# The residual carried in the rows of a mixture-of-experts dispatch, added when a job's result is scaled

**Profiler page.** The page is one execution under the profiler, slowest core; times in us unless marked ns, Lnnn a source line. Parts: engine busy times, 40 slices in busy tenths (PEclk is TensorE's granted clock), DMA queues, the critical chain, the costliest instruction groups (busy, mean ns, idle before and its releaser), DMA issues.

```text
span 298.1 us, 8902 instructions
## 1 busy us (share of the span) xinstructions
PE 256.0 (86%) x2900; PEld 186.7 (63%) x2901; DVE 194.6 (65%) x790; ACT 162.0 (54%) x345; POOL 130.0 (44%) x183
## 2 busy tenths in 40 slices
PE   7799999999989999999999998413799999999600
PEld 2768787878768878788877764311266666666400
DVE  1647877888898888888988966655045445445406
ACT  2334865677556577567658563210377677777300
POOL 5032321231255455384375353785035565555610
PEclk9899999999989999999999999755899999999965
DMA  7994000000000000000000000113222232221048
GB/s 212 307 421 158 26 3 2 2 3 2 2 13 20 11 9 21 11 31 3 11 29 12 11 20 9 32 36 109 64 59 69 72 86 70 80 73 53 25 154 269
DMA packets 18324, 19.40 MB, mean 65 GB/s; under 512 B 3038, under 2 KB 15073, under 8 KB 17904
## 3 DMA queue, kind: packets, MB, share of 16 engines
q1 hardware_dynamic: 13840, 12.60, 14.1%
q0 software_dynamic: 2272, 4.27, 4.6%
q10 hardware_dynamic: 2176, 2.05, 2.1%
HBM read 12.59 MB, written 6.78 MB: 65 GB/s over the span
## 4 chain that ended last, share of the span: by engine, by line
PE 71%; issue 9%; DMA 6%; POOL 5%; DVE 5%; ACT 2%; SPq 0%; ACTq 0%; POOLq 0%; DVEq 0%
PE quad L431 27%; PE sw_bank L431 11%; PE ko_bank L431 10%; PE few_bank L431 7%; PE turn_bank L431 5%; POOL slots L1412 3%; PE quad L512 3%; DMA y_all<-results 2%; DMA wq_sb<-in_wq 2%; PE ko_bank L728 2%; PE quad L715 2%; PE sw_bank L728 1%; PE turn_bank L442 1%; POOL rstd L1356 1%; PE few_bank L550 1%
## 5 line engine op out<-in xcount | busy, mean ns | idle before, releaser
L1356 POOL TENSOR_TENSOR rstd<-var,cst 128x1 f32<-128x1 f32 (+1 forms) x32 | 25.7, 803 | 94.2 <-DVE var L1040 65.8
L1454 POOL DMA_INDIRECT results<-y_sb,meta x39 | 38.0, 975 | 37.7 <-issue 20.7
L431 PE MATMUL quad<-guT_sb,gT_sb 128*128 x78 | 40.5, 601 | 0.6 <-issue 0.3
L1316 DVE TENSOR_TENSOR hid<-jsilu,quad 128x256 f32<-128x256 f32 x39 | 16.4, 421 | 35.2 <-ACT jsilu L891 32.6
L1412 POOL DMA_INDIRECT slots<-pay,slot_i x32 | 33.1, 1035 | 8.9 <-issue 6.9
L903 ACT ACTIVATE gT_sb<-quad,small_sb 128x128 f32<-128x128 f32 x39 | 17.8, 457 | 19.1 <-PE quad L715 17.4
L891 ACT ACTIVATE jsilu<-quad,g_sb 128x256 f32<-128x256 f32 x39 | 18.5, 475 | 16.2 <-PE quad L431 16.2
L832 ACT ACTIVATE etanh<-quad,xscale 128x1024 f32<-128x1024 f32 x16 | 17.8, 1114 | 3.5 <-PE quad L431 3.4
L431 PEld LDWEIGHTS sw_bank<-wo_sb,oT_sb 128*128 128x128 f32 x128 | 15.5, 191 | 6.4 <-issue 5.3
L784 ACT ACTIVATE v_sb<-quad 128x512 f32<-128x512 f32 x16 | 9.6, 598 | 18.1 <-PE quad L431 18.1
L431 PE MATMUL sw_bank<-wo_sb,oT_sb 128*128 128x128 f32 x128 | 18.5, 288 | 0.5 <-ACT oT_sb L784 0.5
(11 more groups left out here) (141 smaller groups left out, 617.7 us busy)
## 6 DMA issues: line engine op xcount, KB each, us to landing
g_sb<-slots SPq DMA_DIRECT2D x39, 66.0 KB, 1.9
guT_sb<-in_guT SPq DMA_DIRECT2D x1, 2048.0 KB, 12.4
ctxT_all<-in_ctxT SPq DMA_DIRECT2D x1, 1024.0 KB, 10.6
downT_sb<-in_downT SPq DMA_DIRECT2D x1, 1024.0 KB, 14.5
y_all<-results SPq DMA_DIRECT2D x3, 256.0 KB, 4.6
y_all<-results ACTq DMA_DIRECT2D x3, 256.0 KB, 5.3
out_y<-res_all SPq DMA_DIRECT2D x3, 256.0 KB, 2.8
slots<-tail_sb SPq DMA_DIRECT2D x11, 66.0 KB
```

The costliest lines, as they stand in the source:

```text
L431: return pe.matmul(o, lhsT=l, rhs=r, start=start, stop=stop, **kw)
L1316: nc.vector.tensor_tensor(hid[k][:, :], jsilu[k][:, :], gu_ps[k][:, F:2 * F], ALU.mult).then_inc(hid_ready, 1)
L1356: nc.gpsimd.tensor_tensor(dst, src, half[:, 0:dst.shape[1]], ALU.pow).then_inc(semaphore, 1)
L1454: nc.gpsimd.indirect_dma_start(results, bass.IndirectOffsetOnAxis(meta[kk][:, 1:2].bitcast(I32), 0), y_sb[kk][:, :], None, bounds_check=TO ...
```

**Timings so far.**

- median of three runs: 305.62 us
- the three runs: 306.55, 305.62, 297.84 us
- the profiled execution: time, span of its trace: 299.9 us, 298.1 us
- mean granted TensorE clock in it: 0.933
- busy share: TensorE, VectorE, ScalarE, GpSimd: 86%, 65%, 54%, 44%
- chain that ended last, by engine: TensorE 71%, issue 9%, DMA 6%, GpSimd 5%, VectorE 5%, ScalarE 2%
- jobs' loads `g_sb<-slots`: 39 of 66 KB, median 1.9 us to landing
- loads of the results `y_all<-results`: 256 KB parts, median 4.6 us (SyncE's queue) and 5.3 us (ScalarE's)

**Computes.**

```python
x = x + attn(layernorm(x))
x = x + xattn(layernorm(x), ctx, mask)
xhat = layernorm(x)
xf = layernorm(xhat) * gamma + beta            # (2048, 128)
probs = softmax(clip(xf @ router_w.T))         # 8 experts
topk_p, topk_i = top_k(probs, 2)               # dense_gate: topk_p at topk_i
for e in range(8):
    xe = xf * dense_gate[:, e:e+1]
    gate, up = split(xe @ gate_up_w[e].T)      # 256 each
    out += (silu(gate) * up) @ down_w[e].T
result = x + xhat + out
```

**Change tried.** The rows grow from 132 to 260 floats. GpSimd writes the sum of the residual into the row of a token's first expert (the row of its second holds zeros there), so nothing is put aside in `res_all`. The scaling of a job's result adds that part of the row, and the final sums add the two results alone. A job's load now waits until the scaling of the job six before it is done, since that reads the ring's buffer.

```diff
-ROW = 132
+C_RES = 132
+ROW = C_RES + 128
...
-        res_all = sb("res_all", [P, NT, D])
+        sum_all = sb("sum_all", [P, NT, D])
...
             def load_job(j, k):
-                after(sp, meta_ready, j - RING)
+                after(sp, y_ready, j - RING)
                 after(sp, jsilu_ready, j - RING)
                 after(sp, g_turned, j - RING)
...
             for n, (lo, hi) in enumerate(PARTS):
-                sp.wait_ge(sum_step, 2 * n + 2)
-                sp.dma_start(o_v[:, lo:hi, :], res_all[:, lo:hi, :]).then_inc(stored, 16)
+                sp.wait_ge(sum_step, n + 1)
+                sp.dma_start(o_v[:, lo:hi, :], sum_all[:, lo:hi, :]).then_inc(stored, 16)
...
-                nc.vector.tensor_scalar(y_sb[k][:, :], y_ps[k % 2], meta[k][:, 0:1], None,
-                                        ALU.mult).then_inc(y_ready, 1)
+                nc.vector.scalar_tensor_tensor(out=y_sb[k][:, :], in0=y_ps[k % 2], scalar=meta[k][:, 0:1],
+                                               in1=g_sb[k][:, C_RES:ROW], op0=ALU.mult,
+                                               op1=ALU.add).then_inc(y_ready, 1)
...
-            dve.wait_ge(res_ready, NT)
             for n, (lo, hi) in enumerate(PARTS):
                 dve.wait_ge(l_y[n], 32)
-                r = res_all[:, lo:hi, :]
-                for c in range(TOPK):
-                    if c > 0:
-                        dve.wait_ge(sum_step, 2 * n + c)
-                    nc.vector.tensor_tensor(r, r, y_all[:, c, lo:hi, :],
-                                            ALU.add).then_inc(sum_step, 1)
+                nc.vector.tensor_tensor(sum_all[:, lo:hi, :], y_all[:, 0, lo:hi, :], y_all[:, 1, lo:hi, :],
+                                        ALU.add).then_inc(sum_step, 1)
...
             def carry(t):
                 after(pool, xhat_ready, t)
                 settle(pool)
-                nc.gpsimd.tensor_tensor(res_all[:, t], x2_sb[t % ROWS], xhat[t % ROWS],
-                                        ALU.add).then_inc(res_ready, 1)
+                if t >= 4:
+                    pool.wait_ge(scattered[t // 2 % 2], 64 * (t // 4))
+                nc.gpsimd.tensor_tensor(pay[t // 2 % 2][:, t % 2, 0, C_RES:ROW], x2_sb[t % ROWS],
+                                        xhat[t % ROWS], ALU.add).then_inc(res_ready, 1)
...
             def scatter(t, c):
                 k = t // 2 % 2
                 after(pool, slot_ready, t + 1)
                 after(pool, pay_ready, t + 1)
+                after(pool, res_ready, t + c // TOPK)
```

**After the run.** The kernel now needs 2.6% more time.

The change makes the kernel slower: over ten runs each, the median is 307.1 us (306.0 to 313.1) after and 300.48 us (297.3 to 306.6) before; the ratio is 1.0259, with a 95% interval of 1.0204 to 1.0315, some 7.8 us (0.0259 x 300.48). The profiled execution after took 308.69 us, its span is 306.9 us, 8.8 us more than before.

The account below looks back on a forecast made before the run. The prediction took TensorE's turning of rows to bound the job stage, with scatters and loads binding both ends. Its terms, 3.9 + 0.5 - 0.7 = +3.7 us on 305.6, gave 309 us, range 301 to 314.

Parts of the forecast that it names:

- closes a loop over three steps of TensorE: Job stage: the load released by the scaled result of job j-6 comes some 0.35 us late, 0.12 us per job.
- The 0.25 us that were added to a load for its longer rows: Job loads: 66 KB more at the tail's 272 GB/s take about 0.25 us, an estimate.
- a loss within 2%: Whole kernel: the forecast class, a small loss of 3.7 us on 305.6; within 2% had chance 0.58.
- A loss over 2%: Whole kernel: loads land 0.6 us later, the loop costs 0.23 us a job, 7.7 in all, 313 us; chance 0.37.
- Each of the 33 jobs pays 0.12 us, together 3.9 us: Job stage: each job refilling a buffer pays a third of the loop's 0.35 us delay, 3.9 us in all.
- Ahead of the jobs the last scatter and the first load each take perhaps 0.25 us more: Between first stage and jobs: doubled bytes delay the last scatter and first load, together 0.5 us.
- I credit 0.7 us: Kernel's end: five additions fewer in the final sums save 0.7 us, limited because later loads land late too.

Follow-up runs that it names:

- the one whose warming reached the first turn: The kernel after with 20 warming matmuls ahead of the first job's load instead of 12, its wait kept: ratio 1.0231 (1.0169 to 1.0294).
- more warming, load released early: The kernel after with 20 warming matmuls instead of 12 and the residual copied aside to release the load early, long rows kept: ratio 1.0101 (1.0051 to 1.0151).

**Why the time came out as it did.**

**What was right.** The measured median, 307.1 us, lies in the range that was given (301 to 314, with 309 as the likeliest). That it lies so near to 309 is partly luck: the forecast loss of 3.7 us was added to a median of three runs, 305.62 us, and over ten runs the median before is 300.48. The prediction said that the job's load, now released by the scaled result of six jobs earlier, closes a loop over three steps of TensorE that is about 0.35 us too long, 0.12 us for each job. That mechanism is the main cause of the measured loss. With the load released early again, by copying the residual aside with the weight, and the long rows kept, the ratio falls from 1.0259 to 1.0101, and the time from the first job's result to the last falls from 68.9 us to the 62.6 us of the kernel before (62.7). In the last 26 jobs the size fits as well: 0.12 us each. The 0.25 us that were added to a load for its longer rows came out as about 0.2 (medians of 1.9 and 2.1 us; a load grew by 64 KB, from 66 to 130, and not by 66). The Trainium skill, "DMA: Bandwidth & Descriptors", section "Anatomy of one DMA", splits a DMA issued by GpSimd into about 2.0 us that don't depend on size and bytes at 436 GB/s; 64 KB would be 0.15 us by it (an estimate). The loads here are issued by SyncE, and the trace has 0.2 us for the same bytes.

**The step that failed** is the size of three terms of the sum, and a fourth that it lacked, and with them the class: a loss within 2%, 3.7 us, was forecast, and 2.59% was measured (2.04 to 3.15%). A loss over 2% had been given a chance of 0.37, by a load that lands 0.6 us later and costs the jobs 7.7 us; it came another way, with a median landing only 0.2 us later.

- "Each of the 33 jobs pays 0.12 us, together 3.9 us": it was 6.2 us. The first seven refilled jobs paid 3.1 us instead of 0.8. Their turns came 3.4 to 3.9 us after the result that released their load, where there were 2.5 to 2.9 before. One cause is in the trace: SyncE issued the first of them 1.06 us after the result, the next ones mostly 0.60. With the wait alone put into the kernel before, this was 1.07 us as well, no landing seen in its trace took over 2.2 us, and the same seven jobs paid 1.1 us. The rest goes with single landings of 3.1 and 2.8 us, when most land in 2.0 to 2.1; no run isolates them. A late load costs nothing while the loads run ahead of the turns: the kernel before had a landing of 2.7 us early in its jobs and lost no step to it. In the loop it goes through to TensorE at once. The prediction reckoned every load like the first one, without a late one.
- "Ahead of the jobs the last scatter and the first load each take perhaps 0.25 us more": the first job's turn came 1.9 us later. The first load took 0.08 us more, but the last scatter 1.8 us (4.08 instead of 2.29). As the trace reads, the cause is the fills of the lists' tails and the scatters issued just ahead of it, which go through the same DMA engines and had doubled (1.60 MB there instead of 0.81); no run tried that alone. The sum had counted the scatter's own bytes only.
- Not in the sum at all: from the first job's turn to its scaled result 8.1 us instead of 6.3. TensorE waited 2.5 us for the first load, where it had waited 0.7, and then ran its first matmuls mostly at 1.2 GHz (granted clock 0.61, before 1.00). This comes with the long rows and not with the wait: it was 8.0 us with the load released early, and 6.3 with the wait alone and short rows.
- "I credit 0.7 us" for the five sums less: the end took 0.4 us longer. The credit itself was nearly right: with long rows the time from the last result to the end is 17.4 and 17.6 us with ten sums and 16.9 to 17.1 with five, some 0.5 us less. What the term left out is the loads of the results, which landed later (256 KB parts in 5.5 and 6.5 us, before 4.6 and 5.3): with ten sums, long rows made that stretch some 0.8 us longer (16.7 and 16.8 us with short ones).

In the trace the four stretches behind the last scatter's issue add up to 1.9 + 1.8 + 6.2 + 0.4 = 10.3 us; with the first stage, 1.6 us shorter in this pair of profiles, the spans differ by 8.8 us, and the runs by 7.8 (6.1 to 9.5). By the runs the wait is 1.58% (2.59 - 1.01), about 4.7 us, by the trace 6.2. The wait put alone into the kernel before, with short rows, cost 1.25% (0.38 to 2.12%, from two runs) and 2.5 us of its job stage; long rows alone 0.79% (0.40 to 1.18%), after a first measurement of 2.2% (1.2 to 3.3%, from two runs), and nothing of the job stage. So each half of the change costs roughly one per cent, and in the traces the job stage loses most when a longer load sits inside the loop.

**What to carry to other kernels.**

When a buffer of a ring is to be read later than before, measure the way from its new last reader to the next use of the same buffer (wake, issue, landing) against what the ring leaves, and with the slowest landings in the trace, not the median. A small copy that frees the buffer early (0.3 us of an engine that had room) was worth 1.6% here. Longer rows cost wherever they are moved in bulk, also in the fills and scatters that nobody thinks of, and work taken from an engine that waits for loads at the end brings less than its busy time (some 0.5 of 2.8 us).

**What the runs showed that had not been expected.**

- Both loads that landed late had instruction fetches beside them. Between 215 and 250 us after there are four instruction packets in all; the answers for the loads issued at 227.63 (landed after 3.1 us) and 234.13 (2.8 us) hold three of them, and the fourth lies beside the load issued at 222.24, which landed in 2.2 us, hardly late. In order, the queues' lines of both answers:

```profile
q8 instruction: 1, 0.02, 2.3%
q14 instruction: 1, 0.01, 0.6%
```

```profile
q14 instruction: 1, 0.01, 1.9%
```

The Trainium skill, "Runtime: NRT & Kernel Launch", section "Instruction fetch mechanics", says that a taken branch to a target out of the fetched window makes a fetch by DMA. The trace fits in so far as all four lie early in the jobs' loop, between 222 and 236 us, and none later. That branches cause them isn't shown, and that they make the loads late wasn't tried; with the wait alone and short rows, a load issued at 227.98 us with such a packet beside it landed in 1.9 us.

- The loads of the results, alike in all kernels, land later with long rows. Of the 256 KB parts, the median is 4.6 us (SyncE's queue) and 5.3 to 5.5 us (ScalarE's) in the two kernels with short rows, 5.4 to 5.5 and 6.2 to 6.5 in the six profiles with long ones, whether one or two sums follow. Why a longer list slows the reading of another tensor stays open.
- Lower clock in the first jobs came in five of six profiles with long rows (7.4 to 8.1 us from the first turn to the first result) and in neither with short ones (6.3). The sixth was the one whose warming reached the first turn. How low the clock is doesn't follow TensorE's idle time before alone: over that stretch it was 0.61 after 2.5 us of idle time, and 0.77 both after 3.0 us (long rows alone, first profile) and after 1.1 (more warming, load released early).
